# A new order of the preparation work inside an attention and mixture-of-experts kernel, with VectorE's share one slot on

## The edit

The table of fills gets new places: the rotated q and k of a self-attention segment are split from slot 12 of the second job on (before: slot 1 of the third), q and k of a cross-attention segment from slot 15 of the first job and slot 8 of the second (before: slots 1 and 11 of the third), the values of a cross segment move into the first job of that segment itself, the last layer norm takes every second slot, and its routing comes some slots later. VectorE does the fills that read a bank one slot on, behind the next slot's row maxima; fills without a bank stay where they were. The normalisation of a job's outputs is done in the slot of its transposes (before: one slot on). On the DMA queue of SyncE, the spill of a split part is still issued with its fill; the transfers from the spill buffer to the stacked q and k are issued up to two parts at a time, once a job, after the transfer of that job's row maxima is done. Since they come earlier, those for the upper 8 heads wait until the exponentials of the segment that used the buffer before are done.

```diff
--- before.py
+++ after.py
@@ -59,8 +59,8 @@
 AT_MAX, AT_MAX_MOVE, AT_MAX_SEND = 19, 20, 21
 AT_EXP, AT_PV = 27, 31
 AT_OT = AT_PV + SLOTS_OF_JOB + 2
-AT_NORM = AT_OT + 1
-N_SLOTS = SLOTS_OF_JOB * (len(JOBS) - 1) + AT_NORM + 1
+AT_NORM = AT_OT
+N_SLOTS = SLOTS_OF_JOB * (len(JOBS) - 1) + AT_NORM + 2
 N_S, N_E = 3, 2
 
 
@@ -77,29 +77,30 @@
 
     for s in range(len(SEGMENTS) + 1):
         at = G * s
+        if s < len(SEGMENTS) and SEGMENTS[s][0] == 1:
+            put(at, 1, ("vc", SEGMENTS[s][1]), 3)
         if s + 1 < len(SEGMENTS):
             a, b = SEGMENTS[s + 1]
             if a == 0:
                 put(at, 4, ("lnx", b))
                 put(at, 11, ("xT", b), 2)
-                put(at, 16, ("qk", b), 3)
-                put(at + 2, 1, ("rT", b), 3)
-                put(at + 3, 2, ("v", b), 3)
+                put(at + 1, 0, ("qk", b), 3)
+                put(at + 1, 12, ("rT", b), 3)
+                put(at + 2, 11, ("v", b), 3)
             else:
                 put(at, 2, ("lny", b))
                 put(at, 10, ("yT", b), 2)
-                put(at + 2, 1, ("qc", b), 3)
-                put(at + 2, 11, ("kc", b), 3)
-                put(at + 3, 5, ("vc", b), 3)
+                put(at, 15, ("qc", b), 3)
+                put(at + 1, 8, ("kc", b), 3)
         if s > 0:
             a, b = SEGMENTS[s - 1]
             put(at + 2, 4, ("oT", b, a), 2)
             put(at + 2, 9, ("o", b, a), 3)
             if a == 1:
-                put(at + 2, 14, ("fin", b))
-                put(at + 3, 8, ("tT", b), 2)
-                put(at + 3, 12, ("logit", b))
-                put(at + 3, 15, ("rank", b))
+                put(at + 2, 14, ("fin", b), 2)
+                put(at + 3, 12, ("tT", b), 2)
+                put(at + 4, 0, ("logit", b))
+                put(at + 4, 3, ("rank", b))
 
 
 add_fills()
@@ -410,26 +411,29 @@
             def load_wo(e, par):
                 sp.dma_start(w_raw[:, par, C * I:2 * C * I], wo_e[e]).then_inc(d_wo[par], 16)
 
-            sent = []
-
-            def stack_part(f, n):
-
-                places = stack_places(f)
-                if n < len(places):
-                    k = cnt.split[f + (n,)]
-                    sp.wait_ge(lo_ready, k + 1)
-                    if k >= NPB:
-                        sp.wait_ge(*sent[k - NPB])
-                    sp.dma_start(spill[k % NPB], parts[:, k % NPB, :, :]).then_inc(d_spill[k % NPB], 16)
-                if n > 0:
-                    k = cnt.split[f + (n - 1,)]
-                    stk, done, c, a = places[n - 1]
-                    sp.wait_ge(d_spill[k % NPB], 16 * (k // NPB + 1))
-                    sp.dma_start(stk[0:3 * HD, 8 * c:8 * c + 8, :], spill[k % NPB].rearrange("(h d) j n -> (d j) h n", h=8)).then_inc(done, 16)
-                    for i, j in enumerate(Q_PLACES if stk in qst else K_PLACES):
-                        sp.dma_start(stk[(3 + i) * HD:(4 + i) * HD, 8 * c:8 * c + 8, :],
-                                     spill[k % NPB, :, j, :].rearrange("(h d) n -> d h n", h=8)).then_inc(done, 16)
-                    sent.append((done, stack_full(a, f[1])))
+            sent, spilled = {}, []
+
+            def stack_next():
+
+                k, (stk, done, c, a), f = spilled.pop(0)
+                n = SEGMENTS.index((a, f[1]))
+                if c == 1 and n >= 2:
+                    sp.wait_ge(e_done, cnt.exp[SEGMENTS[n - 2] + (G - 1,), SLOTS_OF_JOB - 1] + 1)
+                sp.wait_ge(d_spill[k % NPB], 16 * (k // NPB + 1))
+                sp.dma_start(stk[0:3 * HD, 8 * c:8 * c + 8, :], spill[k % NPB].rearrange("(h d) j n -> (d j) h n", h=8)).then_inc(done, 16)
+                for i, j in enumerate(Q_PLACES if stk in qst else K_PLACES):
+                    sp.dma_start(stk[(3 + i) * HD:(4 + i) * HD, 8 * c:8 * c + 8, :],
+                                 spill[k % NPB, :, j, :].rearrange("(h d) n -> d h n", h=8)).then_inc(done, 16)
+                sent[k] = (done, stack_full(a, f[1]))
+
+            def spill_part(f, n):
+
+                k = cnt.split[f + (n,)]
+                sp.wait_ge(lo_ready, k + 1)
+                if k >= NPB:
+                    sp.wait_ge(*sent[k - NPB])
+                sp.dma_start(spill[k % NPB], parts[:, k % NPB, :, :]).then_inc(d_spill[k % NPB], 16)
+                spilled.append((k, stack_places(f)[n], f))
 
             def load_rows(b):
                 sp.dma_start(xb[b][:, :, :], x[b].rearrange("(t p) d -> p t d", p=P)).then_inc(d_x[b], 16)
@@ -439,8 +443,8 @@
 
             def fill(f, n):
                 kind, b = f[0:2]
-                if kind in SPLIT_KINDS:
-                    stack_part(f, n)
+                if kind in SPLIT_KINDS and n > 0:
+                    spill_part(f, n - 1)
                 if f == ("vc", B - 1) and n == 1:
                     full(sp, ("vc", B - 1, 1))
                     sp.wait_ge(rot_ready, B * T)
@@ -472,9 +476,18 @@
                 sp.dma_start(disp[n * CAP:(n + 1) * CAP, :].rearrange("(t p) d -> p t d", p=P),
                              tok[:, :, :]).then_inc(d_zero, 16)
             load_rows(3)
-            for w in walk():
-                if w[0] == "fill":
-                    fill(*w[1:])
+            for f, n in AHEAD:
+                fill(f, n)
+                if spilled:
+                    stack_next()
+            for slot in range(N_SLOTS):
+                j = job_at(slot, AT_MAX_SEND + 3)
+                if j and spilled:
+                    sp.wait_ge(d_max[PAR[j[0], j[1]]][j[2]], max_rows_sent(j))
+                    for _ in range(min(2, len(spilled))):
+                        stack_next()
+                for f, n in FILL.get(slot, ()):
+                    fill(f, n)
 
 
             def load_slots(e, par):
@@ -1154,19 +1167,23 @@
             dve.tensor_copy(cstb[:, :], cst4[:, :]).then_inc(c_ready, 1)
             dve.tensor_copy(junk[:, :], cst[:, C_JUNK - C_ID:C_JUNK - C_ID + T]).then_inc(c_ready, 1)
             dve.wait_ge(c_ready, 4)
-            for w in walk():
-                if w[0] == "fill":
-                    fill(*w[1:])
-                else:
-                    slot = w[1]
-                    for j, n in scores_at(slot):
-                        maxima(j, n)
-                        if n == len(S_USES[j[0]]) - 1:
-                            negate(j)
-                    if job_at(slot, AT_MAX_MOVE):
-                        max_rows(job_at(slot, AT_MAX_MOVE))
-                    if job_at(slot, AT_NORM):
-                        normalise(job_at(slot, AT_NORM))
+            for f, n in AHEAD:
+                fill(f, n)
+            for slot in range(N_SLOTS):
+                for j, n in scores_at(slot):
+                    maxima(j, n)
+                    if n == len(S_USES[j[0]]) - 1:
+                        negate(j)
+                if job_at(slot, AT_MAX_MOVE):
+                    max_rows(job_at(slot, AT_MAX_MOVE))
+                if job_at(slot, AT_NORM):
+                    normalise(job_at(slot, AT_NORM))
+                for f, n in FILL.get(slot - 1, ()):
+                    if f[0] not in NO_BANK:
+                        fill(f, n)
+                for f, n in FILL.get(slot, ()):
+                    if f[0] in NO_BANK or slot == N_SLOTS - 1:
+                        fill(f, n)
 
             def slots_low(par, c):
                 dve.tensor_tensor(x_lo[:, par, c, :], ps[:, c, :], x_hi[:, par, c, :].bitcast(F32), ALU.subtract).then_inc(t_free, 1)
```

## The computation

```python
x = x + self_attention(layernorm(x))          # q, k rotated; causal mask; softmax; value product; Wo
x = x + cross_attention(layernorm(x), ctx)    # q from x, k and v from ctx, biases; softmax; Wo
# experts: top-1 of 8 by logits, rank within the expert, dropped beyond 512
h = gelu(dispatch[e] @ wi[e]); y = h @ wo[e]
out = x + weight[:, None] * y[top1, slot]
```

## The kernel as it stood

| what | before |
|---|---|
| time of 3 runs, median (lowest to highest) | 893.43 us (882.68 to 895.05) |
| the profiled execution: time, span | 892.67 us, 890.6 us |
| mean granted TensorE clock | 0.904 of full |
| busy: TensorE, VectorE, ScalarE, GpSimd | 703.7, 562.2, 416.3, 154.2 us |
| preparation ahead of the first score | 0 to 56 us |
| attention slots | about 56 to 685 us |
| last normalisation, routing, first expert's data | about 685 to 730 us |
| experts and the end | about 730 to 890 us |

### One profiled run, no edit

One profiled execution on the slowest core, in us unless ns is written; L12 is line 12 of the kernel. 1 busy time (PEld: TensorE's weight loads), 2 busy tenths in 40 slices (PEclk: granted clock), 3 DMA queues, 4 the chain that ended last, 5 costly groups with the idle time before them and its releaser, 6 DMA issues. The chain is left out here.

```text
span 890.6 us, 12552 instructions
## 1 busy us (share of the span) xinstructions
PE 703.7 (79%) x4360; PEld 394.4 (44%) x4361; DVE 562.2 (63%) x1340; ACT 416.3 (47%) x848; POOL 154.2 (17%) x147
## 2 busy tenths in 40 slices
PE   0738879888898898987789898799887439999950
PEld 0414534544453352355334323342332339898950
DVE  6347666647468767547886775877760718567543
ACT  0202634545353465643356555357546127576540
POOL 7503202201111110013301011220031410000015
PEclk9868989989997999997899989899989659999985
DMA  9690720450390082048006702960000054355367
GB/s 256 232 161 1 175 41 1 112 103 2 69 165 1 1 172 43 1 91 165 25 1 125 108 1 56 151 245 1 1 30 19 24 191 167 141 209 215 141 217 231
DMA packets 63574, 91.05 MB, mean 102 GB/s; under 512 B 6880, under 2 KB 54368, under 8 KB 60960
## 3 DMA queue, kind: packets, MB, share of 16 engines
q1 hardware_dynamic: 59936, 85.88, 38.6%
q0 software_dynamic: 1536, 4.20, 1.4%
q10 hardware_dynamic: 2048, 0.27, 0.3%
HBM read 62.80 MB, written 27.26 MB: 101 GB/s over the span
## 5 line engine op out<-in xcount | busy, mean ns | idle before, releaser
L594 ACT ACTIVATE prob<-ps 128x512 f32<-128x512 f32 (+3 forms) x512 | 250.6, 519 | 253.9 <-PE ps L751 142.2
L1020 DVE TENSOR_REDUCE mx<-ps 128x1 f32<-128x512 f32 (+3 forms) x512 | 281.0, 584 | 95.2 <-PE ps L733 59.7
L730 PE MATMUL ps<-kst,qst 96*128 96x512 bf16 (+3 forms) x512 | 178.2, 363 | 40.7 <-DVE mx L1020 30.7
L749 PE MATMUL ps<-qst,kst 98*128 98x512 bf16 (+3 forms) x512 | 181.6, 359 | 29.2 <-ACT prob L594 18.1
L749 PEld LDWEIGHTS ps<-qst,kst 98*128 98x128 bf16 x512 | 50.5, 99 | 177.3 <-ACT prob L594 113.0
L765 PE MATMUL ps<-prob,v 128*32 128x512 f32 (+3 forms) x1024 | 122.1, 550 | 4.7 <-ACT pv_sb L661 3.5
L730 PEld LDWEIGHTS ps<-kst,qst 96*128 96x128 bf16 x512 | 52.8, 103 | 77.6 <-DVE mx L1020 45.6
L553 POOL TENSOR_TENSOR parts<-rem,parts 128x512 bf16<-128x512 f32 x32 | 37.0, 1156 | 219.5 <-ACT parts L614 219.5
L733 PE MATMUL ps<-cstb 128*128 128x128 bf16 x256 | 58.9, 232 | 0.0
L751 PE MATMUL ps<-cstb 128*128 128x128 bf16 x256 | 58.7, 230 | 0.0
L716 PE MATMUL ps<-wqkv_sb,xnT 128*128 128x512 f32 (+1 forms) x128 | 50.9, 540 | 4.9 <-DVE att L1048 1.6
(11 more groups left out here) (128 smaller groups left out, 1097.8 us busy)
## 6 DMA issues: line engine op xcount, KB each, us to landing
spill<-parts SPq DMA_DIRECT2D x32, 384.0 KB, 2.8
w_raw<-in_wi SPq DMA_DIRECT2D x10, 1024.0 KB, 6.0
w_raw<-in_wo_e SPq DMA_DIRECT2D x10, 1024.0 KB, 8.2
qst<-spill SPq DMA_DIRECT2D x16, 384.0 KB, 6.1
qst<-spill SPq DMA_DIRECT2D x48, 128.0 KB, 6.9
kst<-spill SPq DMA_DIRECT2D x16, 384.0 KB, 6.9
kst<-spill SPq DMA_DIRECT2D x48, 128.0 KB, 7.4
dsp<-disp SPq DMA_DIRECT2D x11, 512.0 KB, 7.2
```

The source lines that it names most:

```text
L594: act.activation(prob[:, kt, h, q0:S], e_bank[n % N_E][:, q0:S], ACT.Exp, scale=SCALE).then_inc(e_done, 1)
L730: mm = pe.matmul(dst[:, o:o + w], qst[p][0:SROWS, h, qt * P:(qt + 1) * P], kst[p][0:SROWS, h, 0:w], start=True, stop=True)
L749: mm = pe.matmul(dst[:, q0:S], kst[p][0:XROWS, h, kt * P:(kt + 1) * P], qst[p][0:XROWS, h, q0:S], start=True, stop=True)
L1020: i = dve.tensor_reduce(mx[:, JOBS.index(j) % 2, hh, qt:qt + 1], s_bank[k % N_S][:, o:o + w], AX_X, ALU.max)
```

## Timing with the edit

Slower: a run takes 0.67% more time than it did.

| what | before | after |
|---|---|---|
| median of 20 runs each (lowest to highest) | 889.61 us (882.68 to 896.95) | 894.65 us (890.88 to 901.27) |
| ratio after to before, 95% interval | | 1.0067 (1.0042 to 1.0092) |
| the profiled execution: time, span | 892.67, 890.6 us | 891.32, 889.3 us |
| TensorE busy, and the rest of the span | 703.7, 186.9 us | 703.2, 186.1 us |
| mean granted TensorE clock | 0.904 | 0.908 |

The change made the kernel 0.7% slower, where 877 us had been forecast, 16 us under the 893.43 us of the three runs known then. The profiled execution of before lies 3 us over its median and that of after 3 us under it, so the two traces are equally long: they show where time went and came from, not the 5 us between the medians.

A forecast was written before the change was run, and what follows sets the result against it. TensorE was taken to pace the attention slots. From 893 us, less 25 us of its waits, plus 5 for ring banks, gives about 874, taken as 877 for new exponential waits; 8 times in 10 within 861 to 895 us.

The forecast's parts named there:

- 24.6 us of TensorE's waits won: In the attention slots: 14.6 us of waits for the normalisation and 10 us of those for row maxima would go.
- No instruction is removed or added; the projections, splits and transfers only move: Whole kernel: the same instructions run, only at other places; no time was charged for the move itself.
- 3 us for exponentials: TensorE in the attention slots: part of the won time reappears as waits on exponentials, so about 874 becomes 877 us.
- 5 us by my estimate: Two-bank ring of the fills: banks freed a slot later, about 1.2 us, return as TensorE waits in close places, 5 us.
- four waits of before: TensorE's waits: 30.7 us for row maxima, 11.7 and 2.9 us for the normalisation, 18.1 us for exponentials.
- Busy 71.6 of 80 us, so TensorE paces: Middle of the attention slots: TensorE is busiest, so the change wins only what TensorE idles for, not VectorE's own waits.
- 14.6 us for the normalisation should nearly all go: TensorE's waits of 11.7 and 2.9 us for ring banks that the normalisation frees should nearly all vanish.
- A third of the 30.7 us for maxima: TensorE's waits for score banks freed by VectorE's row maxima: a third, 10 us, goes; much comes with serial layer norm arithmetic.
- The 18.1 us for exponentials stay: TensorE's waits for exponentials: 18.1 us before the change, expected to remain.
- Stalls at the splits, near 925 us: Closely set splits: later-freed ring banks stall TensorE twice per part, about 24 parts at 1 us; slower by over 2%, 0.07.

The follow-up runs named there:

- the loosened kernel: Changed kernel with the transposes of rotated q and k and of the routed rows, the logits and the ranks each three slots later: 870.97 us, ratio 0.9813 to before.

## Looking back

### Why the prediction was wrong

The forecast was 877 us: 24.6 us of TensorE's waits won, 5 us lost to ring banks that come free later, and a little given back as waits for exponentials. It started from 893.43 us, the median of three runs; over 20 runs the kernel before takes 889.61. Measured were 894.65 us, a ratio of 1.0067 (1.0042 to 1.0092): 5 us slower, where 16 us faster had been forecast.

**The main cause: the new places set transposes too close behind what they read.** In the changed table the first transpose of the rotated q and k stands three slots behind the last projection (before: eight), and the transposes of the routed rows two slots behind the last part of the layer norm (before: four). In between lie VectorE and GpSimd, and TensorE, in its place in the order, waits for them. With these transposes, the logits and the ranks each three slots later, and nothing else touched, the kernel took 870.97 us, 23.7 us less than the changed kernel and 1.9% less than before (ratio 0.9813, 0.9788 to 0.9838). TensorE's waits for the rotation and for the rows were then 2.2 and 9.9 us, about what they were before the change (2.2 and 10.6). With the routing alone three slots later it took 883.32 us, so the routing cost 11 to 12 us and the two together about 24. The share of the rotated q and k, 10 to 12 us, is the difference; it was not run by itself, and the traces show 7 us in the jobs that hold them.

**The step that failed** is "No instruction is removed or added; the projections, splits and transfers only move": the forecast put the move itself at nothing. Besides 3 us for exponentials it charged only that ring banks (the two PSUM banks that the fills share) come free a slot later, "5 us by my estimate". It never held the slot numbers of writer and reader in the new table against each other. The terms of its sum were four waits of before and this one estimate; none was a distance that the diff shortens. In its place the runs showed 24 us for readers that stand three and two slots behind their writers instead of eight and four.

**"5 us by my estimate" for the ring: too small, and laid to the wrong part.** TensorE's waits for ring banks that others than the normalisation free rose by 9.7 us (3.0 to 12.7 us, at most 2.8 us in one line). With VectorE's old order and the new places they were 12.5 us, with the new order and the old places 4.0 us: the close places made them, not the slot by which VectorE works later. The 2.3 us among them in front of the values of a cross segment, for the bank that the logits hold, were gone with the logits three slots later. In the loosened kernel 8.5 us were left. A right term here would not have turned the forecast round: 24.6 us won less 9.7 is still a gain.

**Why 24 us and not the 16 us of the waits themselves.** Between the changed kernel and the loosened one TensorE's waits fell by 6.7 us for the rotation (8.9 to 2.2 us), 6.9 us for the rows (16.8 to 9.9 us) and 2.3 us for the bank of the logits. But a wait of 2.38 us for the rotation was followed by 3.4 us at 1.2 GHz, half of full speed, in which a 512-column score took 0.63 us instead of 0.38; and at the rows of the second sequence the clock was at the lower level from the end of the first wait, 1.45 us, for 6.8 us, in which a group of value products took 1.93 us instead of 1.07. Between the two profiled executions 13.5 of 19.9 us lie outside TensorE's busy time and 6.4 us inside, in the same 4360 matmuls. The clock rose with the loosening, and not by the chance of one execution: its mean was 0.891 to 0.908 of full in all 20 runs of the changed kernel and 0.912 to 0.919 in all four of the loosened one. How many microseconds of the 24 are the clock's is read off one pair of executions and was not run by itself: with VectorE's order alone in the old table, where the places are those of before, the profiled execution also had 696.8 us of busy time. The Trainium skill, in "TensorE: Matmul & The Clock Gate", section "A second HAM failure mode: psum-queue depth-cycling", tells of a kernel that cycles through PSUM banks, whose TensorE idles briefly between groups of matmuls and whose clock swings for it, so that throughput is lost though a matmul at full clock is no slower; by that, short waits cost more than their length, and the trace here agrees (0.31 and 0.22 us for the same 128-column matmul behind and ahead of the wait).

**"Busy 71.6 of 80 us, so TensorE paces": right, and not enough.** VectorE's waits at fills, up to 2.9 us, were worth little by themselves: after the change VectorE waits for scores instead (90 to 145 us) and for the transposed outputs (19 to 43 us), and with the normalisation put one slot back the time did not fall (897.37 us). But TensorE's busy time is no measure of how far it is from its best: it is 79% of the span in the changed kernel and 80% in one that is 24 us faster. The Trainium skill says in "Perfetto Trace Analysis", section "Identifying the Most-Contended Engine", that matmul busy share is not a good measure of how close one is to the roofline; this case agrees.

**"14.6 us for the normalisation should nearly all go": right.** Both lines left the list of TensorE's waits. With VectorE's order alone in the old table they were still 8.4 us (5.0 and 3.4), in the changed kernel with VectorE's old order they were gone as well, and with the normalisation one slot on again 4.0 and 1.6 us were back: it is the slot of the normalisation that won them.

**"A third of the 30.7 us for maxima": 14.3 us went, but not by VectorE's order,** so that this term came near is luck. With that order alone in the old table they stayed at 27.6 us; with the new table and the old order they were 16.5 us. It was the places that thinned them out.

**"The 18.1 us for exponentials stay": wrong.** They rose to 30.2 us, where the forecast gave back 3, and stayed at 28.0 us in the loosened kernel, so this is a lasting price of the new places, of the size of what was won on the maxima. That the loosened kernel's 870.97 us lie near the forecast of 877 is therefore no proof of its sum.

**"Stalls at the splits, near 925 us", the way to the other side:** not seen. TensorE's waits for banks that the splits free were 2.8 us (1.8 before), in 28 parts, where the forecast counted 24. The slower side came from another place, and by 5 us.

**VectorE's order.** In the old table, by itself, it made the kernel faster, 882.83 us (ratio 0.9921, 0.9885 to 0.9958). With the new places it made it slower: without it the changed kernel took 889.58 us (ratio 1.0021, 0.9996 to 1.0047). It puts the rotation one slot nearer to the transposes that had been set nearer already: the wait there was 1.39 us with the old order, at full clock behind it, and 2.38 us with the new one. That this accounts for the whole 5 us is not shown; over the span the waits for the rotation were 6.1 us without the new order and 8.9 us with it, those for the rows the same (16.7 and 16.8). In the loosened table its worth is open, 870.97 us with it and 875.22 us without, ratios whose intervals overlap.

**What else stays open:** the kernels with the new order of the stacking transfers start their first score at 57.1 to 58.3 us, the two with the old one at 55.8 and 56.1 us. That is 1 to 2 us read from eight traces and was not run by itself.

### What to carry to other kernels

In a schedule that every engine walks in order, check a new table by the distance of each reader from its writer on another engine, not only by which waits of before it removes; a wait that is moved from the engine that does not pace to the one that does is a loss. A change that lets one engine work later shortens all distances behind that engine, so what wins by itself (7 us here) can lose beside another change: undo each alone, and read the new lines of the pacing engine's waits first, since they name the place. Here three slots more for a few transposes turned +0.7% into -1.9%.

### What the runs showed of the hardware

A wait of TensorE of 1.39 us for the rotated rows left the clock at its upper level (128-column matmuls of 0.22 us behind it). One of 2.38 us at the same place in the order was followed by the lower level (0.31 us) in all three kernels that have it, the changed one, the one with the normalisation a slot later and the one with the routing alone later; in the changed one it lasted 3.4 us. Waits of 2.33 and 2.67 us for exponentials, at 98.9 us in the changed kernel and 97.5 us in the one with the old order, had the lower level within 1.5 us as well. But at the routed rows it came already at the end of a wait of 1.45 us, so the length of one wait alone does not tell, and what else decides these traces do not show. That idle stretches this short show in the clock had not been expected; the forecast priced a wait at its own length.
